# Two key blocks of attention products together, one ring of three PSUM banks, and a new table of places in the dense layer of a two-layer graph network

## The chip, the cores and the metric

The kernel runs on one core of a Trainium2 chip. Its time is device microseconds (us) for one execution. Five engines run at once and wait for each other by semaphores: TensorE (PE in the profile; its weight loads are PEld), VectorE (DVE), ScalarE (ACT), GpSimd (POOL) and SyncE (SP), which here only issues DMAs. ScalarE issues DMAs too. Each engine works through its own list of instructions strictly in the order in which the program wrote it.

## The reference, cut to what matters

Sixteen graphs of 512 nodes with 384 features and a 0/1 adjacency each; everything in float32.

```python
h = jnp.maximum(_layernorm(x, axis=-1), 0.0)
x = x + _L0_gnn_ref(h, adj, ...)      # graph layer: 12 heads, masked softmax, ELU, gate
h = jnp.maximum(_layernorm(x, axis=-1), 0.0)
x = x + _L1_gnn_ref(h, ..., adj)      # dense layer, below

q = _heads(seq_inputs @ Wq + bq)      # 6 heads of 64
k = _heads(seq_inputs @ Wk + bk)
v = _heads(seq_inputs @ Wv + bv)
scores = jnp.einsum('bhqd,bhkd->bhqk', q, k) / np.sqrt(HEAD_SIZE)
bias = jnp.where(graph_mask, 0.0, NEG)[:, None]
probs = jax.nn.softmax(scores + bias, axis=-1)
ctx = jnp.einsum('bhqk,bhkd->bhqd', probs, v)
return ctx @ Wf + bf
```

The end of the graph layer is `gate * elu(feat_out) + (1 - gate) * h + x`.

## The kernel before

The kernel has two phases, one behind the other. The graph phase (about the first 839 us) does the graph layer and stores its parts in HBM: the raw attention sums, the gate, the normalised input and the mean row. The dense phase (the rest) loads these parts, finishes the graph layer, and does the dense layer. The change is in the dense phase, but for two helpers that both phases call (`half_gate`, `blend`).

**Slots and entries.** `dense_slots` runs 17 slots. In slot c, three batches are at work at once: `att` (batch c) is in its attention, `f` (batch c+1) is normalised and turned into queries and keys, `pre` (batch c+2) has its graph layer finished. `tail` (batch c-1) ends its attention and is projected. Each engine's part is a function `slot` that loops over 12 entries `e`; an entry is one pair of heads g = e // 4 and one tile of 128 queries t = e % 4. What stands in which entry is written by hand in tables of numbers (`V_AT`, `OWN_QK_AT`, and so on), which all engines read.

**An entry on TensorE.** First `scores` (L1712 and L1713: four products of 512 columns, into `a_ps_s`). Then `turn_prob` of the key block that is four entries back (L1723: eight transposes of 128x128, into `a_ps_p`). Then `attend` of the block that is five entries back (L1736: for each of the pair's two heads a product with 64 columns of weights and 512 moving columns, one into the lower and one into the upper half of the partitions of `a_ps_o`; a float32 product of this kind gives two records, so one block gives four). Then what the tables put there: queries and keys (`front_qk`, nine products of 512 columns), values (`values`, nine of 384), the projection (`project`, nine of 384), all three at L1669 in `split_product`, and the transposes of the normalised input (`front_transpose`, L1676).

**An entry on VectorE.** Two row maxima (L1825, which also free the banks of the scores), the residual, the low halves of what the entry before produced (`fronts(att, f, e - 1)`: L410, L1809), the copy of half of the turned block (L1833), then reciprocal, scaled context (L1850) and its low half (L1856), then layer norm statistics (L343), and ELU (L332 and L336). **On ScalarE:** the high halves (L398), two exponentials (L1606), the other half of the turned block (L1612), the doubling of the keys by two DMAs (`double_keys`, L420), the context's high half, the mean row's share (`lone_share`, L301) and the exponential of ELU (L307).

**Buffers.** The transposed probabilities have two places, so a block's transposes need the copies of the block before, and its attention product must be done before the block after next is copied. The PSUM banks of queries, keys, values and transposed input are a ring of two (`a_ps_f`); the projection has a bank of its own (`a_ps_m`). There is one buffer each for the parts of `pre` (`a_raw`, `a_gate`, `a_h`), and one (`a_res`) for the sum that is stored.

**SyncE's queue** is in order too: in each slot it loads the parts of `pre`, the adjacency of `f` and the residual of `tail`, then `x` of `pre`, stores `pre`'s result, and at the end stores `tail`, for which it waits until the last residual is added. **GpSimd** does the gathering (L255 to L261), the gate (L267), the bias (L1524), the mask (L1516) and the blending (L276, L278), then the last addition (L286).

## Time and profile before

| | us |
|---|---|
| median of 3 runs (1871.91 to 1873.98) | 1872.9 |
| the profiled execution | 1874.03 |
| its span, first to last instruction | 1871.7 |
| TensorE busy in the span | 1798.7 (96%) |
| VectorE busy | 1541.3 (82%) |
| ScalarE busy | 1102.7 (59%) |
| GpSimd busy | 535.0 (29%) |
| mean granted TensorE clock | 0.994 of full |

The span and the time of the same execution differ by 2.3 us, which lie around the kernel. Busy time of TensorE is modelled at its ends, since products overlap; more telling is the distance from one start to the next, which the timeline gives. The dense phase starts with the first scores at 839 us. From there the batches follow each other in steps of 64.9, 65.6 and then, 13 times, about 63.5 us (one of 62.8), counted from the first score product of a batch to the first of the next.

### The profile page before, as it was taken

To read this page: it belongs to the slowest core of one execution; us is meant where nothing else is said; L and a number is where in the kernel's file an instruction comes from. 1 tells how busy PE (TensorE), PEld (TensorE's weight loads), DVE (VectorE), ACT (ScalarE), POOL (GpSimd) and SP (SyncE) were. 2 spreads that over 40 slices of the span, in tenths; PEclk is the share of its full clock that TensorE was granted. 3 is DMA by queue.
4 is the path that set the end of the run, shared out by engine and by line. 5 is a ranking of instruction groups with operands and counts; after the bars stand their busy time and mean duration, and the time that the engine had idled before them with its cause. 6 is when DMAs were issued, how large, how long until landed. Compare 5 with 4: busy or idle time off the path is not lost.

```text
span 1871.7 us, 30071 instructions
## 1 busy us (share of the span) xinstructions
PE 1798.7 (96%) x9360; PEld 1175.2 (63%) x9360; DVE 1541.3 (82%) x2973; ACT 1102.7 (59%) x2488; POOL 535.0 (29%) x478
## 2 busy tenths in 40 slices
PE   5999999999999999978899999999999999999999
PEld 4555555555555555536667776777677777777776
DVE  4888899998998998867688878887888888788766
ACT  4455555454554444527676766766676667676654
POOL 0000011111111011005435543654365345535110
PEclk9999999999999999989999999999999999999999
DMA  4333533344453333333442343344234523452221
GB/s 125 137 142 127 183 129 140 142 142 159 142 214 125 126 139 121 128 107 117 118 138 79 121 152 109 100 124 157 87 105 135 163 66 126 135 158 62 63 74 57
DMA packets 112321, 232.80 MB, mean 124 GB/s; under 512 B 13138, under 2 KB 75108, under 8 KB 112164
## 3 DMA queue, kind: packets, MB, share of 16 engines
q1 hardware_dynamic: 93444, 205.31, 31.8%
q10 hardware_dynamic: 18720, 25.58, 5.5%
q8 instruction: 76, 1.25, 0.3%
q14 instruction: 81, 0.66, 0.1%
HBM read 154.32 MB, written 63.95 MB: 117 GB/s over the span
## 4 chain that ended last, share of the span: by engine, by line
PE 86%; DVE 5%; issue 4%; ACT 4%; DMA 1%; POOL 0%; SPq 0%; DVEq 0%; ACTq 0%; POOLq 0%
PE g_ps_o L1119 18%; PE a_ps_f L1669 17%; PE a_ps_o L1736 10%; PE a_ps_p L1723 9%; PE g_ps_f L1000 9%; PE a_ps_m L1669 6%; PE a_ps_s L1712 5%; PE a_ps_s L1713 5%; DVE g_prob L1254 3%; PE g_ps_t L1090 3%; PE g_ps_f L1069 2%; PE a_ps_f L1676 1%; PE g_ps_f L1008 1%; ACT g_thT L877 1%; ACT g_h L844 1%
## 5 line engine op out<-in xcount | busy, mean ns | idle before, releaser
L1254 DVE SCALAR_TENSOR_TENSOR g_prob<-g_g_all,g_qb,g_adjT 128x512 f32<-128x512 f32 x768 | 539.8, 773 | 59.1 <-PE g_ps_o L1119 57.3
L1119 PE MATMUL g_ps_o<-g_prob,g_h 128*33 128x512 f32 x1536 | 378.1, 601 | 8.7 <-DVE g_prob L1254 8.7
L1825 DVE CUSTOM_DVE_ANT_0 a_prob<-a_ps_s,a_mask 128x512 f32<-128x512 f32 x384 | 250.2, 688 | 155.3 <-PE a_ps_s L1713 153.5
L1606 ACT ACTIVATE a_prob<-a_prob,a_neg_max 128x512 f32<-128x512 f32 x384 | 274.2, 715 | 154.5 <-DVE a_neg_max L1825 152.4
L1119 PEld LDWEIGHTS g_ps_o<-g_prob,g_h 128*33 128x33 f32 x1536 | 87.9, 111 | 239.6 <-issue 154.6
L1736 PE MATMUL a_ps_o<-a_probT,a_v 128*64 128x512 f32 x768 | 206.9, 617 | 0.0
L1723 PE MATMUL a_ps_p<-a_ident,a_prob 128*128 128x128 f32 x1536 | 202.1, 273 | 0.0
L1723 PEld LDWEIGHTS a_ps_p<-a_ident,a_prob 128*128 128x128 f32 x1536 | 179.4, 141 | 30.5 <-ACT a_probT L1612 2.9
L777 POOL TENSOR_TENSOR g_rstd<-g_mv,a_minus_half 128x4 f32<-128x4 f32 x16 | 19.3, 1204 | 622.2 <-DVE g_mv L1174 613.1
L398 ACT ACTIVATE a_half<-a_ps_f,a_b_cols 64x512 fp32r<-64x512 f32 x192 | 131.0, 682 | 91.4 <-PE a_ps_f L1669 86.6
L1712 PE MATMUL a_ps_s<-a_half,a_half 128*128 128x512 f32 x384 | 155.1, 404 | 8.5 <-DMA a_half<-a_half 6.4
L410 DVE SCALAR_TENSOR_TENSOR a_half<-a_ps_f,a_b_cols,a_half 64x512 fp32r<-64x512 f32 x192 | 143.7, 749 | 19.4 <-ACT a_half L398 14.5
L922 ACT ACTIVATE g_raw<-g_ps_t 128x256 f32<-128x256 f32 x96 | 37.2, 388 | 200.6 <-PE g_ps_t L1090 200.2
L1713 PE MATMUL a_ps_s<-a_half,a_half 128*128 128x512 f32 x384 | 151.9, 396 | 0.0
L1833 DVE COPY a_probT<-a_ps_p 128x512 f32<-128x512 f32 x192 | 132.1, 688 | 6.0 <-PE a_ps_p L1723 3.1
L255 POOL TENSOR_TENSOR a_raw<-a_raw 128x384 f32<-128x384 f32 x64 | 63.0, 984 | 238.7 <-DMA a_raw<-raw_scratch 238.7
L1669 PE MATMUL a_ps_f<-a_hT_hi,a_w_hi 128*128 128x512 f32 x282 | 121.1, 429 | 5.7 <-issue 5.7
L1612 ACT ACTIVATE a_probT<-a_ps_p 128x512 f32<-128x512 f32 x192 | 113.0, 588 | 7.6 <-PE a_ps_p L1723 5.3
L1669 PE MATMUL a_ps_f<-a_hT_lo,a_w_hi 128*128 128x512 f32 x282 | 111.4, 395 | 0.0
L1669 PE MATMUL a_ps_f<-a_hT_hi,a_w_lo 128*128 128x512 f32 x282 | 110.9, 393 | 0.0
L1669 PEld LDWEIGHTS a_ps_f<-a_hT_hi,a_w_hi 128*128 128x128 f32 x282 | 53.0, 188 | 88.8 <-issue 80.2
L276 POOL TENSOR_TENSOR a_raw<-a_raw,a_gate 128x384 f32<-128x384 f32 x64 | 68.5, 1070 | 112.2 <-DVE a_raw L336 111.1
(177 smaller groups left out, 3646.7 us busy)
## 6 DMA issues: line engine op xcount, KB each, us to landing
g_g_all<-g_rows_scratch SPq DMA_DIRECT2D x96, 512.0 KB, 5.8
raw_scratch<-g_raw SPq DMA_DIRECT2D x16, 794.0 KB, 3.4
a_raw<-raw_scratch SPq DMA_DIRECT2D x16, 794.0 KB, 6.1
g_xin<-x SPq DMA_DIRECT2D x16, 768.0 KB, 6.3
h_scratch<-g_h SPq DMA_DIRECT2D x16, 768.0 KB, 3.2
gate_scratch<-g_gate SPq DMA_DIRECT2D x16, 768.0 KB, 5.7
a_gate<-gate_scratch SPq DMA_DIRECT2D x16, 768.0 KB, 8.0
a_h<-h_scratch SPq DMA_DIRECT2D x16, 768.0 KB, 9.7
```

What stands on the lines that cost most here:

```text
L410: dve.scalar_tensor_tensor(out=lo[a][to, :], in0=bank[own, :], scalar=le.b_cols[own, i, g:g + 1], in1=hi[a][own, :], op0=ALU.add, op1=ALU. ...
L1000: mm = pe.matmul(out, lhs, rhs, start=n == 0, stop=n == len(terms) - 1)
L1119: pe.matmul(ps_o[pr % 2][64 * a:64 * a + GE + 1, :], h2[att.parity][:, m, h], prob[:, n % 8], start=m == 0, stop=m == NT - 1).then_inc(pro ...
L1254: dve.scalar_tensor_tensor(out=prob[:, n % 8], in0=g_all[:, g_slot(b, pr) + a], scalar=qb[p][:, m, h:h + 1], in1=adjT[p][:, m], op0=ALU.ma ...
L1606: act.activation(tile, tile, ACT.Exp, bias=neg_max[:, h, t:t + 1], scale=-1.0, accum_out=den[:, h, t:t + 1]).then_inc(exp_done.sem, 1)
L1669: mm = pe.matmul(out, lhs, rhs, start=n == 0, stop=n == len(terms) - 1)
L1712: pe.matmul(ps_s[a][:, :], q, le.k_twice[at][a][:, :], start=True, stop=False)
L1713: pe.matmul(ps_s[a][:, :], q, le.k_rest[at][a][:, :], start=False, stop=True).then_inc(score_ready.sem, 1)
L1723: mm = pe.transpose(ps_p[a][:, t * P:(t + 1) * P], prob[:, prob_slot(b, g, t, a), m * P:(m + 1) * P], ident[:, :])
L1736: pe.matmul(ps_o[64 * a:64 * a + AE, :], v[b.parity][:, m, AE * h:AE * (h + 1)], probT[:, 2 * (n % 2) + a], start=m == 0, stop=m == NT - 1 ...
L1825: dve.tensor_tensor_reduce(out=prob[:, prob_slot(b, g, t, a)], in0=ps_s[a][:, :], in1=mask[b.parity][:, t], scale=-1.0 / AE ** 0.5, scalar ...
L1833: dve.tensor_copy(probT[:, 2 * (n % 2) + 1], ps_p[1][:, :]).then_inc(probT_dve.sem, 1)
```

## The change

The attention products are no longer in every entry. In even entries TensorE does two key blocks, six and five entries back, right behind the scores and ahead of the transposes; in odd entries it does none. The projection no longer has a bank of its own: its bank becomes the third of one ring, whose order of uses is written out in `ring_uses`, and each use waits for the readers of the use three places before it. Queries, keys, values, projection, residual, statistics, shares, exponentials and ELU get new entries. SyncE stores a batch one slot later, behind the load of the parts instead of ahead of it. On GpSimd the gate, the bias and the mask, each one instruction over four tiles before, become four instructions each, with a count of the semaphore for each tile, and the mask moves behind the first two tiles' blending.

```diff
--- before.py
+++ after.py
...
     pool.sem_inc(le.alone_pool, 1)
-    pool.tensor_scalar(le.gate[:, :, :], le.gate[:, :, :], 0.5, 0.5, ALU.mult, ALU.add
-                       ).then_inc(le.gate_done.sem, 1)
+    for t in range(NT):
+        pool.tensor_scalar(le.gate[:, t], le.gate[:, t], 0.5, 0.5, ALU.mult, ALU.add).then_inc(le.gate_done.sem, 1)
 
 
 def blend(pool, le, b, t):
 
-    if t == 0:
-        pool.wait_ge(le.gate_done.sem, le.gate_done.done(b, 1))
+    pool.wait_ge(le.gate_done.sem, le.gate_done.done(b, t + 1))
...
-        front_uses = (
-            [(("hT", k), (hi_done, k + 1), (lo_done, k + 1)) for k in range(KT)]
-            + [(("qk", n), (qk_hi, 2 * n + 2), (qk_lo, 2 * n + 2)) for n in range(2 * (APAIRS - 1))]
-            + [(("v", t), (v_done, t + 1)) for t in range(NT)]
-            + [(("qk", n), (qk_hi, 2 * n + 2), (qk_lo, 2 * n + 2)) for n in range(2 * (APAIRS - 1), 2 * APAIRS)]
-        )
-        place = {use[0]: n for n, use in enumerate(front_uses)}
+        def qk_use(n):
+            return ("qk", n), (qk_hi, 2 * n + 2), (qk_lo, 2 * n + 2)
+
+        def v_use(t):
+            return ("v", t), (v_done, t + 1)
+
+        def hT_use(k):
+            return ("hT", k), (hi_done, k + 1), (lo_done, k + 1)
+
+        def out_use(t):
+            return ("out", t), (res_done, t + 1)
+
+
+        OWN, NEXT, PREVIOUS = 0, 1, -1
+        ring_uses = [
+            (OWN, qk_use(2)), (OWN, qk_use(3)), (OWN, v_use(0)), (OWN, v_use(1)), (OWN, v_use(2)),
+            (OWN, qk_use(4)), (OWN, qk_use(5)), (OWN, v_use(3)),
+            (NEXT, hT_use(0)), (NEXT, hT_use(1)), (PREVIOUS, out_use(0)), (NEXT, hT_use(2)), (PREVIOUS, out_use(1)),
+            (NEXT, qk_use(0)), (NEXT, qk_use(1)), (PREVIOUS, out_use(2)), (PREVIOUS, out_use(3)), (NEXT, qk_use(1)),
+        ]
+        ring = [*le.front_bank, ps_m]
+        assert len(ring_uses) % len(ring) == 0
+        place = {}
+        for n, (_, use) in enumerate(ring_uses):
+            place.setdefault(use[0], n)
 
         def bank(name, i):
-            return ps_f[place[(name, i)] % 2]
-
-        def wait_bank(pe, batch, name, i):
-
-            n = place[(name, i)]
-            last = n - 2 if n >= 2 else max(m for m in range(len(front_uses)) if m % 2 == n)
-            for done, count in front_uses[last][1:]:
-                pe.wait_ge(done.sem, done.done(batch, count if n >= 2 else count - done.per_batch))
+            return ring[place[(name, i)] % len(ring)]
+
+        def wait_bank(pe, att, name, i):
+
+            n = place[(name, i)] - len(ring)
+            while att.index == LAST and ring_uses[n][0] == NEXT:
+                n -= len(ring)
+            slot = att if n >= 0 else Batch(att.j, att.c - 1)
+            whose, use = ring_uses[n]
+            for done, count in use[1:]:
+                pe.wait_ge(done.sem, done.done(Batch(slot.j, slot.c + whose), count))
...
         def out_bank(b, t):
-            return last_banks[t] if b.index == LAST else ps_m
-
-        V_AT = {2: (0, 1), 3: (2, 3)}
-        OWN_QK_AT = {0: (2,), 1: (3,), 4: (4,), 5: (5,)}
-        NEXT_QK_AT = {8: (0,), 9: (1,)}
+            return last_banks[t] if b.index == LAST else bank("out", t)
+
+        V_AT = {2: (0,), 3: (1, 2), 5: (3,)}
+        OWN_QK_AT = {1: (2, 3), 4: (4,), 5: (5,)}
+        NEXT_QK_AT = {9: (0, 1)}
         TRANSPOSE_AT = {6: (0, 1), 7: (2,)}
-        PROJECT_AT = {6: 0, 7: 1, 10: 2, 11: 3}
-        RESIDUAL_AT = {7: 0, 8: 1, 11: 2}
-        LAST_RESIDUAL_AT = {11: 3}
+        PROJECT_AT = {7: 0, 8: 1, 10: 2, 11: 3}
+        RESIDUAL_AT = {8: 0, 9: 1}
+        LAST_RESIDUAL_AT = {10: 2, 11: 3}
         OWN_DOUBLE_AT = {2: 1, 6: 2}
         NEXT_DOUBLE_AT = {10: 0}
-        STATS_AT = {0: (0, 1), 2: (2, 3)}
-        SHIFT_AT = 3
-        NORM_AT = {4: (0, 1), 5: (2, 3)}
-        SHARE_AT = {1: (0, 1), 2: (2, 3)}
-        EXP_AT = (2, 3, 5, 6)
-        ELU_AT = (3, 4, 6, 7)
+        STATS_AT = {0: (0, 1), 1: (2, 3)}
+        SHIFT_AT = 2
+        NORM_AT = {3: (0, 1), 4: (2, 3)}
+        SHARE_AT = {1: (0, 1, 2, 3)}
+        EXP_AT = {3: (0, 1), 5: (2,), 8: (3,)}
+        ELU_AT = {4: (0, 1), 6: (2,), 9: (3,)}
         END = Batch(0, NBATCH - 1)
...
                 if pre is not None:
                     load_parts(sp, le, parts, pre)
+                if tail is not None and tail.index > 0:
+                    store(Batch(tail.j, tail.c - 1))
                 if f is not None:
                     load_adj(sp, le, adj, f)
...
                     store_x1(sp, le, x1, pre)
-                if tail is not None and tail.index < LAST:
-                    store(tail)
...
-                pool.tensor_scalar(mask[f.parity][:, :, :], le.adj8[:, :, :], -NEG, NEG, ALU.mult, ALU.add
-                                   ).then_inc(mask_done.sem, 1)
+                for t in range(NT):
+                    pool.tensor_scalar(mask[f.parity][:, t], le.adj8[:, t], -NEG, NEG, ALU.mult, ALU.add
+                                       ).then_inc(mask_done.sem, 1)
...
-                pool.tensor_tensor(sums(b)[:, :, :], sums(b)[:, :, :],
-                                   bf_all[:, :].unsqueeze(1).broadcast_to([P, NT, D]), ALU.add
-                                   ).then_inc(res_biased.sem, 1)
+                pool.sem_inc(alone_pool, 1)
+                for t in range(NT):
+                    pool.tensor_tensor(sums(b)[:, t], sums(b)[:, t], bf_all[:, :], ALU.add).then_inc(res_biased.sem, 1)
...
                     add_bias(att)
+                if pre is not None:
+                    blend(pool, le, pre, 0)
+                    blend(pool, le, pre, 1)
                 if f is not None:
                     make_mask(f)
                 if pre is not None:
-                    for t in range(NT):
-                        blend(pool, le, pre, t)
+                    blend(pool, le, pre, 2)
+                    blend(pool, le, pre, 3)
                     add_guest(pool, le, pre)
...
+                pe.wait_ge(res_done.sem, res_done.done(Batch(b.j, b.c - 1), NT))
...
-                pe.wait_ge(res_done.sem, res_done.done(b, t))
+                wait_bank(pe, Batch(b.j, b.c + 1), "out", t)
...
                         scores(att, e)
+                    if e % 2 == 0:
+                        for lag in (NT + 2, NT + 1):
+                            entry = entry_at(att, tail, e, lag)
+                            if entry is not None:
+                                attend(*entry)
                     entry = entry_at(att, tail, e, NT)
                     if entry is not None:
                         turn_prob(*entry)
-                    entry = entry_at(att, tail, e, NT + 1)
-                    if entry is not None:
-                        attend(*entry)
                     if tail is not None and att is not None and e in PROJECT_AT:
                         project(tail, PROJECT_AT[e])
                     if att is None and e == NT:
                         project_last(tail)
                     if att is not None:
+                        for n in OWN_QK_AT.get(e, ()):
+                            front_qk(att, n)
                         for t in V_AT.get(e, ()):
                             values(att, t)
-                        for n in OWN_QK_AT.get(e, ()):
-                            front_qk(att, n)
```

TensorE, entry 0 of a regular slot, with `a_ps_s` the scores, `a_ps_p` the transposes of probabilities, `a_ps_o` the attention products and `a_ps_f` a front bank. Before:

```order
L1712 MATMUL a_ps_s<-a_half_70,a_half_66 128x512
L1713 MATMUL a_ps_s<-a_half_72,a_half_66 128x512
L1712 MATMUL a_ps_s<-a_half_71,a_half_67 128x512
L1713 MATMUL a_ps_s<-a_half_73,a_half_67 128x512
L1723 MATMUL a_ps_p<-a_ident,a_prob 128x128 x8
L1736 MATMUL a_ps_o<-a_probT,a_v 64x512 x2
L1669 MATMUL a_ps_f<-a_hT_hi,a_w_hi_49 128x512
```

The transposes follow the scores, one block's two attention products follow them, and the query product of the own batch begins in the same entry. The same place now, with the beginning of entry 1:

```order
L1736 MATMUL a_ps_s<-a_half_70,a_half_66 128x512
L1737 MATMUL a_ps_s<-a_half_72,a_half_66 128x512
L1736 MATMUL a_ps_s<-a_half_71,a_half_67 128x512
L1737 MATMUL a_ps_s<-a_half_73,a_half_67 128x512
L1760 MATMUL a_ps_o<-a_probT,a_v 64x512 x4
L1747 MATMUL a_ps_p<-a_ident,a_prob 128x128 x8
L1736 MATMUL a_ps_s<-a_half_70,a_half_66 128x512
L1737 MATMUL a_ps_s<-a_half_72,a_half_66 128x512
L1736 MATMUL a_ps_s<-a_half_71,a_half_67 128x512
L1737 MATMUL a_ps_s<-a_half_73,a_half_67 128x512
L1747 MATMUL a_ps_p<-a_ident,a_prob 128x128 x8
L1693 MATMUL a_ps_f<-a_hT_hi,a_w_hi_49 128x512
```

Two blocks (four products) stand between scores and transposes, entry 0 has no product of the front, and entry 1 has no attention product.

SyncE, from the load of `x` to the load of the residual, where `a_guest` is the place for `x`, `a_raw`, `a_hmean`, `a_gate` and the first `a_h` loaded are the parts, and `out<-a_res` is the store of a result. Before:

```order
L231 DMA a_guest<-x 128x4x384 [waits a_elu_done]
L238 DMA x_scratch<-a_h 128x4x384 [waits a_x1_done]
L1479 DMA out<-a_res 128x4x384 [waits a_res_done]
L222 DMA a_raw<-raw_scratch 128x1588 [waits a_x1_done]
L223 DMA a_hmean<-hmean_scratch 128x384
L224 DMA a_gate<-gate_scratch 128x1536
L225 DMA a_h<-h_scratch 128x1536
L245 DMA a_adj_59<-adj 128x4x512 [waits a_mask_done]
L1473 DMA a_res<-x_scratch 128x4x384 [waits a_out_stored,a_x1_out]
```

and now:

```order
L231 DMA a_guest<-x 128x4x384 [waits a_elu_done]
L238 DMA x_scratch<-a_h 128x4x384 [waits a_x1_done]
L222 DMA a_raw<-raw_scratch 128x1588 [waits a_x1_done]
L223 DMA a_hmean<-hmean_scratch 128x384
L224 DMA a_gate<-gate_scratch 128x1536
L225 DMA a_h<-h_scratch 128x1536
L1499 DMA out<-a_res 128x4x384 [waits a_res_done]
L245 DMA a_adj_59<-adj 128x4x512 [waits a_mask_done]
L1493 DMA a_res<-x_scratch 128x4x384 [waits a_out_stored,a_x1_out]
```

The store stands behind the four loads of parts; the wait for the last residual no longer holds these back.

GpSimd, from the gate to the blending, where `a_res` is the residual and `a_mask` the mask. Before:

```order
L267 TENSOR_SCALAR a_gate<-a_gate 128x1536 [waits a_gate_in]
L1524 TENSOR_TENSOR a_res<-a_res,a_bf_all 128x1536 [waits a_res_in]
L1516 TENSOR_SCALAR a_mask_74<-a_adj_59 128x2048 [waits a_adj_in,a_max_done]
L276 TENSOR_TENSOR a_raw<-a_raw,a_gate 128x384 [waits a_elu_done,a_gate_done]
L278 TENSOR_TENSOR a_raw<-a_raw,a_h 128x384 [waits a_x1_done]
```

and now:

```order
L268 TENSOR_SCALAR a_gate<-a_gate 128x384 [waits a_gate_in]
L268 TENSOR_SCALAR a_gate<-a_gate 128x384 x3
L1547 TENSOR_TENSOR a_res<-a_res,a_bf_all 128x384 [waits a_res_in]
L1547 TENSOR_TENSOR a_res<-a_res,a_bf_all 128x384 x3
L275 TENSOR_TENSOR a_raw<-a_raw,a_gate 128x384 [waits a_elu_done,a_gate_done]
L277 TENSOR_TENSOR a_raw<-a_raw,a_h 128x384 [waits a_x1_done]
L275 TENSOR_TENSOR a_raw<-a_raw,a_gate 128x384 [waits a_elu_done,a_gate_done]
L277 TENSOR_TENSOR a_raw<-a_raw,a_h 128x384 [waits a_x1_done]
L1537 TENSOR_SCALAR a_mask_74<-a_adj_59 128x512 [waits a_adj_in,a_max_done]
L1537 TENSOR_SCALAR a_mask_74<-a_adj_59 128x512 x3
```

Three long instructions have become twelve shorter ones, and the mask comes behind the first two tiles' blending.

## Rows read from the trace of the kernel before

**Rows 1.** Busy time by stretch: us, busy time and instructions by engine, granted clock, DMA.

```profile
1414.29:1477.81 63.52, 62.81 (x331) 45.43 (x331) 52.39 (x109) 44.06 (x94) 30.57 (x28) 1.00 0.38 120
...
904.00:910.00 6.00, 6.00 (x23) 4.19 (x24) 3.68 (x10) 2.11 (x5) 0.00 (x0) 0.72 0.72 209
```

**Rows 2.** Timeline of TensorE, one entry: start us, us, engine, line, tiles, count.

```profile
1304.30 0.40 PE L1713 MATMUL a_ps_s<-a_half,a_half 128*128 128x512 f32 x1
1304.54 1.04 PE L1723 MATMUL a_ps_p<-a_ident,a_prob 128*128 128x128 f32 x8
1305.50 1.08 PE L1736 MATMUL a_ps_o<-a_probT,a_v 128*64 128x512 f32 x4
1306.51 0.44 PE L1669 MATMUL a_ps_f<-a_w_hi,a_hT_hi 128*128 128x384 f32 x1
1306.79 0.34 PE L1669 MATMUL a_ps_f<-a_w_lo,a_hT_hi 128*128 128x384 f32 x1
```

**Rows 3.** Timeline of TensorE in the last slot, without scores.

```profile
1859.21 1.09 PE L1723 MATMUL a_ps_p<-a_ident,a_prob 128*128 128x128 f32 x8
1860.23 1.94 PE L1736 MATMUL a_ps_o<-a_probT,a_v 128*64 128x512 f32 x8
1862.10 0.44 PE L1750 MATMUL a_ps_s<-a_w_hi,a_c_hi 128*128 128x384 f32 x1
```

**Rows 4.** Timeline of TensorE in the graph phase.

```profile
407.56 0.33 PE L1000 MATMUL g_ps_f<-g_w_lo,g_hT_hi 128*128 128x384 f32 x1
407.73 0.34 PE L1000 MATMUL g_ps_f<-g_w_hi,g_hT_lo 128*128 128x384 f32 x1
408.00 3.63 PE L1119 MATMUL g_ps_o<-g_prob,g_h 128*33 128x512 f32 x16
```

**Rows 5.** Timeline of TensorE, entries 6 and 8 of one slot.

```profile
1450.00 0.44 PE L1669 MATMUL a_ps_m<-a_w_hi,a_c_hi 128*128 128x384 f32 x1
...
1452.19 1.06 PE L1676 MATMUL a_ps_f<-a_ident,a_h 128*128 128x128 f32 x8 [0.36 <-issue]
...
1459.99 1.08 PE L1736 MATMUL a_ps_o<-a_probT,a_v 128*64 128x512 f32 x4
...
1461.42 0.47 PE L1669 MATMUL a_ps_f<-a_hT_hi,a_w_hi 128*128 128x512 f32 x1 [0.35 <-issue]
```

**Rows 6.** Group rows of that slot: busy us, mean ns of one.

```profile
L1606 ACT ACTIVATE a_prob<-a_prob,a_neg_max 128x512 f32<-128x512 f32 x24 | 17.1, 715 | 9.0 <-DVE a_neg_max L1825 8.9
...
L1825 DVE CUSTOM_DVE_ANT_0 a_prob<-a_ps_s,a_mask 128x512 f32<-128x512 f32 x24 | 15.6, 688 | 8.6 <-PE a_ps_s L1713 8.5
...
L1833 DVE COPY a_probT<-a_ps_p 128x512 f32<-128x512 f32 x12 | 8.3, 688 | 0.2
```

**Rows 7.** Timelines of VectorE and ScalarE in entries 0 and 1.

```profile
1418.05 1.01 DVE L343 BATCH_NORM_STATS2 a_stats<-a_h 128x6 f32<-128x384 f32 x2
...
1419.66 1.39 ACT L398 ACTIVATE a_half<-a_ps_f,a_b_cols 64x512 fp32r<-64x512 f32 x2 [1.78 <-PE a_ps_f L1669]
...
1423.73 1.11 ACT L301 ACTIVATE a_guest<-a_hmean,a_raw 128x384 f32<-128x384 f32 x2
```

**Rows 8.** Timelines of VectorE and GpSimd around ELU and the bias.

```profile
1440.50 2.18 DVE L332 SCALAR_TENSOR_TENSOR a_raw<-a_guest,a_raw 128x384 f32<-128x384 f32 x1
...
1452.85 0.56 DVE L332 SCALAR_TENSOR_TENSOR a_raw<-a_guest,a_raw 128x384 f32<-128x384 f32 x1
...
1438.76 3.51 POOL L1524 TENSOR_TENSOR a_res<-a_res,a_bf_all 128x1536 f32<-128x1536 f32 x1
```

**Rows 9.** DMA issues by line with median us to landing, of two stretches.

```profile
a_half<-a_half ACTq DMA_DIRECT2D x2, 128.0 KB, 2.3
...
a_half<-a_half ACTq DMA_DIRECT2D x2, 128.0 KB, 8.8
```

**Rows 10.** A load of SyncE in a regular slot; TensorE behind slot 0.

```profile
1479.15 0.45 SPq L222 DMA_DIRECT2D a_raw<-raw_scratch  x1
...
903.86 0.77 PE L1712 MATMUL a_ps_s<-a_half,a_half 128*128 128x512 f32 x1 [6.37 <-DMA a_half<-a_half]
```

25 lines of the change are left out of this document (13 added, 12 removed).

## The prediction

> **What bounds the kernel now.** I read the busy time by stretch first. A regular slot of the dense phase lasts 63.52 us and TensorE is busy for 62.81 of them at the full clock (1.00, 2.4 GHz), VectorE for 52.39, ScalarE for 44.06, GpSimd for 30.57 [rows 1]. So nearly all that leaves TensorE's list leaves the slot, and VectorE comes next, 11 us behind. Then the timeline of one entry, from start to start: transposes to attention products 0.96 us (1304.54 to 1305.50), one block's products 1.01, the first front product 0.28 [rows 2], where the step between two such products is 0.17 (407.56 to 407.73) [rows 4]. And last, where TensorE waits: in entry 6 nine products take 2.19 us up to the transposes, where 9 x 0.17 and the 0.11 of a first one make 1.64; in entry 8 the block of 1.01 takes 1.43 [rows 5]. These waits are 0.97 us of a slot.
>
> **The paired products.** A block costs TensorE more than its own 1.01: the product behind it is 0.11 longer, and the way in costs something. For the way in the nearest row is the graph phase's: into products of 33 columns the step is 0.27, where 0.17 is usual, so 0.10 [rows 4]; eight transposes alone are then 0.86. Two blocks now: 2 x (0.96 + 1.01 + 0.11) = 4.16 us. What two blocks cost back to back stands in the trace once, at the very end: 1.87 us (1860.23 to 1862.10), not 2.02, and eight transposes behind a block and ahead of one take 1.02 (1859.21 to 1860.23), so 0.06 more than between scores and a block [rows 3]. With the change: way in 0.10 + 1.87 + transposes behind them 0.92 + the odd entry's transposes 0.86 = 3.75. That saves 0.41 us a pair. From scores into a block no row of the dense phase goes; it may be free (then 0.51). Whether a front product right behind transposes is dearer isn't in my rows either; at the 0.11 that it is behind a block the pair saves 0.30. I take 0.41, since the way in is the same change of weight width as in the graph phase and the transposes use the full width as the products do. 16 batches of 12 blocks are 96 pairs, one of which is there already: 95 x 0.41 = 39 us, with the bounds 28 to 48.
>
> A row and a rule stand against each other here. The row: in the back-to-back stretch the third and fourth product start without a gap, 0.15 us sooner than a block that stands alone [rows 3]. The Trainium skill's "TensorE: Matmul & The Clock Gate", The mechanism, says that a weight load overlaps running products only where its row group differs; all these use all rows. By that rule the second block's loads would be exposed as the first's, a pair would save 0.26 and the whole 25 us. One row decides for 0.41; the case is the third rival below.
>
> **The waits of the ring.** The wait in entry 6 is for a bank that query product 5's readers must leave. With three banks the first transposed input waits for the readers of product 4, an entry older, and only the second for those of product 5. Without the projection and with the pair ahead it wants to start 3.8 us into entry 6, where it now wants 4.5; VectorE, if on time, has read product 5 by then (if not: below). In entry 8 query product 0 waited for the last transposed input; it moves to entry 9, one entry later. Both waits go: 0.97 x 13 regular slots = 13 us. The projection loses its own bank, but its residuals are in the entries right behind it, and the bias that these need is done near entry 4. I cost the ring itself at nothing; its cover is that VectorE is no more than an entry late.
>
> **The first slots.** Behind slot 0 TensorE sits 6.37 us for the doubled keys [rows 10]: the DMA of the doubling took 8.8 us to land, against 2.3 at the same entry of a regular slot [rows 9], since the loads of parts went out just ahead of it, with no store to hold them back. Then it works 6 us at a mean clock of 0.72, so partly at 1.2 GHz, which costs 6 x 0.28 = 1.7 us [rows 1]. The last exponential of ELU moves from entry 6 to 8 and ELU to 9, so `x` and with it the next parts are loaded behind the doubling in slot 0 too. Some wait stays, since slot 0 has no projections to hide the DMA behind: I leave 1.4 us. That gives 6.7 us.
>
> **What is added.** TensorE's entries were nearly even; now they are from 3.4 us (11) and 3.8 (0, 7) to 6.0 (1, 4, 9). In units of rows: scores 0.93 (4 x 0.24, less rounding), pair 1.97 with its way in, transposes 0.92 or 0.86, products of 512 columns 2.1, of 384 1.56 [rows 2 to 4]. Entry 0 is 3.82, 1 is 5.97, 2 is 5.39, so entry 3 begins at 15.2 and wants to transpose at 16.1. It may do so once both halves of the block of entry 2 are copied. VectorE: the transposes of entry 0 now end at 3.8 instead of 1.8, then copy, reciprocal, context and two statistics, some 2.8 us at 0.6 each step [rows 6, 7], to 6.6. Only then the row maxima of entry 1 start, which could at 4.7. ScalarE follows: two exponentials of 0.71 [rows 6], copy and context half to 9.9, four shares of 0.55 to 12, four high halves of 0.69 to 14.8 [rows 7], two exponentials and a copy to 16.9. VectorE meanwhile does the other two statistics, two maxima, four low halves and its copy, to 17.4. So TensorE waits 0.9 us in entry 3. Worked on in the same way, VectorE is 2 us late in entry 5 (two ELU tiles in entry 4 instead of one), which costs 0.3 before the pair and 0.3 before the transposed input of entry 6; from entry 7 to 11 I find no wait. New waits: 1.5 us x 15 slots = 22 us, an estimate. Its bounds: nothing, and 3.0 a slot (twice as much, if each of the six pairs finds its copy half a microsecond late).
>
> A row and a rule once more. ELU's first instruction takes 2.18 us while GpSimd is in its bias of 3.51, and 0.56 alone [rows 8]. With the bias in four pieces a VectorE instruction with two SBUF inputs waits for one piece of some 0.9 us. The Trainium skill's "SBUF — State Buffer", Who interferes with whom, says that the one that starts first holds the shared ports for its whole instruction and the other is blocked fully; by it, blending tile 0 now falls right onto ELU of tile 1 and adds up to two pieces, 1.8 us, in entry 4, half of which would reach TensorE: 13 us more, 1852. My 2 us of lateness hold one such piece.
>
> **The end and the rest.** In the last slot transposes 8 to 11 no longer alternate with blocks: block 9's transposes wait for block 8's copies, and each pair for the copy of the transposes right ahead. Five gaps of about half a copy of 0.69 [rows 6] and one block more in that slot, less what pairing already counted: +2.5 us. The parts' loads go out 1.3 us after a slot's start now (1479.15 against 1477.81) [rows 1, 10]; they then follow the stored result of `pre`, which by the moved ELU ends near 61.5 in a slot of that length. That is 1 to 2 us sooner, and GpSimd waited anyway for ScalarE's shares in entry 1: nothing. The cover is that idle GpSimd; without it the gathering would be late by the same microsecond or two. Smaller pieces on GpSimd: nothing, since it works half of the time.
>
> **Sum.** 1874.0 (the profiled execution) - 39 - 13 - 6.7 + 22 + 2.5 = 1839.8. The median of the runs lies 1.1 lower: 1839.
>
> **The rivals.**
> No new waits: the engines keep up, since they are busy for 52 and 44 of 60 us. 1839 - 22 = 1817. For it: the sums; against it: the order in entries 0 to 3 above.
> Engines late everywhere: each pair waits for a copy made 2 to 3 us before, and loses what it saves. Each even entry 0.6 us, 3.6 a slot and 54 in all, against my 22: 1871, no change. For it: VectorE's load; against it: short entries stand next to long ones.
> The second block's loads exposed: 95 x 0.15 more: 1853.
> Slower: the parts' loads meet the doubling of the keys in every slot as they did behind slot 0. The landing grows by 6.5 us [rows 9], of which my schedule covers 2.3 (issue 56.4, last landing 59.3, next scores 61.6); 4.2 and the clock's 1.7 are 5.9 a slot, x 15 = 88 us, with slot 0's 6.7 not gained either: 1839 + 88 + 7 = 1934. It decides from the point where `pre`'s result is stored before the doubling is issued, 5 us sooner than I have it; between, part of it.
> Parts no sooner: then the third edit does nothing, as I cost it.
>
> **How the numbers follow.** Forecast 0.58 (1826 to 1852), no new waits 0.16, loads exposed 0.07, engines late 0.13, slower 0.06. The range leaves out half of the late case and the slow one, and goes down to no new waits with a bit of the 48: 1813 to 1862. No change is what a measurement can't tell, within 0.2% or 3.7 us. Half of the late case is still faster, 0.05 of it lies around no change or above: faster 0.90, same 0.03, slower 0.07.
>
> **What would show it.** In the timeline a pair of 1.87 us in every even entry, and transposes of 0.92 behind it. From first score to first score about 61.6 us in regular slots. No idle time before L1700's transposes and before query product 0; idle time before the transposes of entry 3 and the pair of entry 6, ended by copies. TensorE busy in a slot down by 2.4 us. No 6 us wait behind slot 0. I am wrong if pairs take 2.0 or the odd transposes pass 0.86, if the slot is over 63, or if scores of entry 0 wait for `a_half`.

## The result, and the profile after

The changed kernel takes 1859.0 us (median of 4 runs, 1857.5 to 1860.7) where the kernel before takes 1873.4 (4 runs beside it): ratio 0.9924, interval 0.9912 to 0.9936. It is faster by 14.4 us. The forecast was 1839, 34 us faster, so the gain is less than half of it; 1859 lies inside the range of 1813 to 1862.

The profiled execution took 1860.7 us with a span of 1858.4. One regular slot of it in the view of busy time by stretch (length and busy us of TensorE, weight loads, VectorE, ScalarE, GpSimd, then the granted clock), which answers to [rows 1]:

```profile
1343.96:1406.79 62.83, 60.39 (x332) 45.34 (x332) 49.04 (x109) 43.65 (x96) 31.55 (x37) 1.00 0.41 122
```

TensorE's own work fell by 2.42 us, as forecast (2.4). The slot fell by 0.7 only: 2.44 us of it are now idle on TensorE, where 0.71 were. The timeline of TensorE says where, first in entry 3 and then in entry 6:

```profile
1359.77 0.39 PE L1737 MATMUL a_ps_s<-a_half,a_half 128*128 128x512 f32 x1
1360.80 1.29 PE L1747 MATMUL a_ps_p<-a_ident,a_prob 128*128 128x128 f32 x8 [0.64 <-ACT a_probT L1636]
...
1377.11 0.39 PE L1737 MATMUL a_ps_s<-a_half,a_half 128*128 128x512 f32 x1
1379.29 1.94 PE L1760 MATMUL a_ps_o<-a_probT,a_v 128*64 128x512 f32 x8 [1.80 <-issue]
1381.16 1.09 PE L1747 MATMUL a_ps_p<-a_ident,a_prob 128*128 128x128 f32 x8
1382.09 0.60 PE L1700 MATMUL a_ps_m<-a_ident,a_h 128*128 128x128 f32 x4
```

The pair is there and lasts 1.87 us (1379.29 to 1381.16), as the last slot of before had it [rows 3], the transposes behind it 0.93, and the transposed input follows without the wait of [rows 5]. But ahead of the pair stand 1.80 us for which the profile names no releaser. ScalarE's timeline of the same time shows what ends just before:

```profile
1374.23 0.72 ACT L1630 ACTIVATE a_prob<-a_prob,a_neg_max 128x512 f32<-128x512 f32 x1 [1.59 <-DVE a_neg_max L1851]
...
1375.78 0.60 ACT L1636 ACTIVATE a_probT<-a_ps_p 128x512 f32<-128x512 f32 x1
...
1376.27 0.71 ACT L1621 ACTIVATE a_c_hi<-a_context,a_b_cols 128x512 fp32r<-128x512 f32 x1
1376.89 0.52 ACT L306 ACTIVATE a_guest<-a_raw 128x384 f32<-128x384 f32 x1
1377.30 1.37 ACT L397 ACTIVATE a_half<-a_ps_f,a_b_cols 64x512 fp32r<-64x512 f32 x2
1378.70 0.49 ACT L1599 ACTIVATE a_v<-a_ps_f 128x384 f32<-128x384 f32 x1
```

The copies of the transposed block ended near 1376.4 (ScalarE) and 1377.1 (VectorE), when TensorE came. The pair starts 0.1 us behind `a_v`, the copy of value tile 3. `attend` waits for all four value tiles at its first block, and the change moved the last of them from entry 3 to entry 5.

The lengths of the twelve entries, from first score product to first score product, in one regular slot of each run (us; the run in the last column is told below). Slots of one run differ, mostly in entry 3:

```
entry            0    1    2    3    4    5    6    7    8    9   10   11   slot
before         5.09 5.10 6.13 6.14 5.10 5.10 6.08 5.00 5.57 5.10 4.57 4.57  63.52
after          3.74 6.01 5.37 6.00 5.90 5.44 6.47 3.80 5.47 5.91 5.37 3.36  62.83
pair only      5.90 3.85 6.93 4.93 5.90 3.86 7.44 4.85 5.98 3.86 5.37 4.42  63.28  e1
own tile       3.74 6.01 5.37 6.02 5.89 5.44 4.63 3.81 5.47 5.91 5.37 3.36  61.02  e2
no pair        2.90 7.22 4.56 6.34 5.10 6.66 4.08 5.01 4.66 7.13 4.56 4.75  62.97  e3
long pieces    3.74 6.01 5.37 6.08 5.97 5.44 8.77 3.80 5.47 5.91 5.37 3.36  65.30  e7
share in 3     3.74 6.01 5.37 5.31 5.89 5.44 5.09 3.81 5.48 5.91 5.37 3.36  60.76  e14
```

By slot, span against span: up to the first scores +1.3, slot 0 -5.0 (64.88 to 59.86), slot 1 -0.3, slots 2 to 13 together -5.5 (63.53 to 63.07 each), slot 14 -2.0, the eleven entries of slot 15 -2.8, the end +0.9; in sum -13.3. Slot 0 has lost the wait for the doubled keys [rows 10], as forecast; what waits there now is shorter:

```profile
898.72 0.66 PE L1747 MATMUL a_ps_p<-a_ident,a_prob 128*128 128x128 f32 x4 [0.88 <-DVE a_probT L1859]
900.18 0.47 PE L1736 MATMUL a_ps_s<-a_half,a_half 128*128 128x512 f32 x1 [0.80 <-DVE a_neg_max L1851]
```

### The profile page after: what moved, and what is told of

Same layout as the page of the kernel before. It is cut to its first block, busy times and chain, and to the rows that moved or that the text cites. A ratio compares the mean times of both kernels' runs of the same rounds, so it can differ in the third digit from the quotient of the medians.

```text
span 1858.4 us, 30278 instructions
## 1 busy us (share of the span) xinstructions
PE 1764.9 (95%) x9360; PEld 1173.4 (63%) x9360; DVE 1492.8 (80%) x2973; ACT 1096.8 (59%) x2488; POOL 558.7 (30%) x622
## 3 DMA queue, kind: packets, MB, share of 16 engines
q8 instruction: 76, 1.25, 0.3%
## 4 chain that ended last, share of the span: by engine, by line
PE 78%; ACT 7%; issue 6%; DVE 5%; DMA 2%; ACTq 1%; POOL 1%; SPq 0%; DVEq 0%; POOLq 0%
PE g_ps_o L1118 18%; PE a_ps_f L1693 15%; PE g_ps_f L999 9%; PE a_ps_p L1747 9%; PE a_ps_o L1760 8%; PE a_ps_s L1736 4%; PE a_ps_s L1737 4%; DVE g_prob L1253 3%; PE a_ps_m L1693 3%; PE g_ps_t L1089 3%; PE g_ps_f L1068 2%; ACT a_half L397 1%; ACT a_guest L300 1%; PE g_ps_f L1007 1%; ACT g_thT L876 1%
## 5 line engine op out<-in xcount | busy, mean ns | idle before, releaser
L1747 PEld LDWEIGHTS a_ps_p<-a_ident,a_prob 128*128 128x128 f32 x1536 | 170.9, 141 | 110.5 <-issue 47.7
L1747 PE MATMUL a_ps_p<-a_ident,a_prob 128*128 128x128 f32 x1536 | 208.4, 277 | 12.1 <-ACT a_probT L1636 10.5
L1760 PE MATMUL a_ps_o<-a_probT,a_v 128*64 128x512 f32 x768 | 187.5, 609 | 25.4 <-issue 25.0
L1760 PEld LDWEIGHTS a_ps_o<-a_probT,a_v 128*64 128x64 f32 x768 | 48.2, 137 | 114.4 <-issue 106.0
L409 DVE SCALAR_TENSOR_TENSOR a_half<-a_ps_f,a_b_cols,a_half 64x512 fp32r<-64x512 f32 x130 | 97.4, 749 | 16.4 <-ACT a_half L397 12.8
L397 ACT ACTIVATE a_half<-a_ps_f,a_b_cols 64x512 fp32r<-64x512 f32 x130 | 88.4, 680 | 4.8 <-PE a_ps_f L438 2.4
L255 POOL TENSOR_TENSOR a_raw<-a_raw 128x384 f32<-128x384 f32 x64 | 58.4, 913 | 100.3 <-DMA a_raw<-raw_scratch 100.3
L1736 PEld LDWEIGHTS a_ps_s<-a_half,a_half 128*128 128x128 f32 x384 | 72.4, 189 | 20.9 <-issue 6.2
L1089 PEld LDWEIGHTS g_ps_t<-a_ident,g_oT 128*128 128x128 f32 x384 | 41.3, 140 | 68.8 <-issue 67.0
L1737 PEld LDWEIGHTS a_ps_s<-a_half,a_half 128*128 128x128 f32 x384 | 72.8, 189 | 9.9
```

What stands on the lines that cost most here:

```text
L1736: pe.matmul(ps_s[a][:, :], q, le.k_twice[at][a][:, :], start=True, stop=False)
L1737: pe.matmul(ps_s[a][:, :], q, le.k_rest[at][a][:, :], start=False, stop=True).then_inc(score_ready.sem, 1)
L1747: mm = pe.transpose(ps_p[a][:, t * P:(t + 1) * P], prob[:, prob_slot(b, g, t, a), m * P:(m + 1) * P], ident[:, :])
L1760: pe.matmul(ps_o[64 * a:64 * a + AE, :], v[b.parity][:, m, AE * h:AE * (h + 1)], probT[:, 2 * (n % 2) + a], start=m == 0, stop=m == NT - 1 ...
```

## The experiments

Ratios are to the kernel before, run on the same chip; medians of 4 to 11 runs. Differences from the changed kernel are between medians of runs made apart; taken by the ratios instead they come out within 1.5 us of the same.

**e1: the pair alone**, in the kernel before.

```diff
+                    if e % 2 == 0:
+                        for lag in (NT + 2, NT + 1):
+                            entry = entry_at(att, tail, e, lag)
+                            if entry is not None:
+                                attend(*entry)
                     entry = entry_at(att, tail, e, NT)
                     if entry is not None:
                         turn_prob(*entry)
-                    entry = entry_at(att, tail, e, NT + 1)
-                    if entry is not None:
-                        attend(*entry)
```

> The kernel before with one part of the change alone: the attention products of two key blocks together in even entries. Table, two-bank ring and everything else are those of before, so the value tiles are still made in entries 2 and 3. Theory (the prediction's sum with its first term right): 96 pairs less one that stays at the end save 0.41 us each, so 1873.4 - 39 = 1834 us, less up to 13 us where the longer even and shorter odd entries make transposes wait for the copies of the entry before: 1834 to 1848. Rival (the pair saves little, as it would with weight loads that are not hidden, 0.26 each): 1849 or more. Rival (the gain was eaten by the pair itself, since copies come late in odd entries): within 5 us of 1859 or more, with waits before the transposes in most odd entries.

1871.1 us, ratio 0.9995 (0.9986 to 1.0004): nothing. The theory fell, though entries 0 to 5 save 0.43, 0.41 and 0.43 us a pair of entries, and 8 and 9 save 0.8. Entries 6 and 7 lose 1.2 and 10 and 11 lose 0.7. TensorE's timeline of entries 6 and 7 and of entry 11, then its weight loads in the pair of entry 6, then VectorE's and GpSimd's work ahead of it:

```profile
1254.72 2.70 PE L1736 MATMUL a_ps_o<-a_probT,a_v 128*64 128x512 f32 x8
...
1263.79 0.41 PE L1669 MATMUL a_ps_m<-a_w_hi,a_c_hi 128*128 128x384 f32 x1 [0.81 <-DVE a_res L1865]
...
1283.76 0.41 PE L1669 MATMUL a_ps_m<-a_w_hi,a_c_hi 128*128 128x384 f32 x1 [0.81 <-DVE a_res L1865]
```

```profile
1255.63 0.19 PEld L1736 LDWEIGHTS a_ps_o<-a_probT,a_v 128*64 128x64 f32 x2 [0.71 <-ACT a_probT L1612]
1256.34 0.19 PEld L1736 LDWEIGHTS a_ps_o<-a_probT,a_v 128*64 128x64 f32 x2 [0.53 <-DVE a_probT L1835]
```

```profile
1250.66 2.13 DVE L336 SCALAR_TENSOR_TENSOR a_raw<-a_raw,a_h 128x384 f32<-128x384 f32 x1
...
1255.60 0.69 DVE L1835 COPY a_probT<-a_ps_p 128x512 f32<-128x512 f32 x1
```

```profile
1250.29 2.09 POOL L1516 TENSOR_SCALAR a_mask<-a_adj 128x2048 bf16<-128x2048 uint8 x1
```

Odd entries are 1.2 us shorter, so projections 1 and 3 come sooner to the one bank all four share, whose last reader is a residual behind two row maxima on VectorE. Each loses 0.97 us (step of 1.08 for 0.11). And the pair of entry 6 takes 2.63 us instead of 1.87. TensorE's timeline shows no idle time in it, but that of the weight loads does: the second block's first head starts at 1255.63, behind ScalarE's copy, and its second head only at 1256.34, behind VectorE's, which was done at 1256.29. VectorE is late there in part because its ELU instruction took 2.13 us beside GpSimd's long mask, where 0.56 is usual. So in the kernel before the pair meets the projections' one bank and a late VectorE. The changed kernel gives the projections other banks and also has a new table and another order on GpSimd; which of these lets the pair pay was not tested one by one.

**e2: each product waits for its own value tile**, in the changed kernel.

```diff
                 if m == 0:
                     pe.wait_ge(ctx_done.sem, ctx_done.done(b, g))
-                    pe.wait_ge(v_done.sem, v_done.done(b, NT))
+                pe.wait_ge(v_done.sem, v_done.done(b, m + 1))
```

> The changed kernel, but the attention product of key block m waits for the copy of value tile m, which is all it reads, where it waited for all four tiles. Theory (after the trace of the changed kernel): in entry 6 TensorE waits 1.8 us for ScalarE's copy of value tile 3, which stands behind the exponentials of entry 5, the high half of the context, the guest exponential and two high halves of key and query; so entry 6 falls from 6.47 to about 4.7 us in 13 slots, 25 us with the slot at the start whose clock also fell (8.40 us), and the time is 1859 - 25 = 1834 us. Rival (the wait is for VectorE's copy of the probabilities of entry 5, late behind the two ELU tiles of entry 4, as the prediction had it): that copy ends within 0.1 us of when TensorE comes to the pair, so the wait stays or only a part goes: 1855 us or more. Rival (the wait moves to the next copy on ScalarE, entry 7): 1845 to 1855.

1829.9 us, ratio 0.9772 (0.9758 to 0.9785), 29 us below the changed kernel. Entry 6 is 4.63 us and the pair starts behind the scores:

```profile
1359.36 0.39 PE L1737 MATMUL a_ps_s<-a_half,a_half 128*128 128x512 f32 x1
1359.68 1.94 PE L1760 MATMUL a_ps_o<-a_probT,a_v 128*64 128x512 f32 x8
```

**e3: e2 without the pair** (the first edit undone).

> The run before this one (each product waits for its own value tile) with the pair undone: one key block's products in each entry, behind the transposes, as in the kernel before; ring of three banks, new table and sooner loads stay. Theory: the pair is worth 0.41 us, 95 times, so this is 39 us above the run with pairs and own value tiles, about 1871 us if that takes 1834; waits before the transposes of entry 3 go, since those come sooner only with the pair, and would give 10 us back: 1861 to 1873. Rival (pairs save 0.26): 25 us above. Rival (pairs worth nothing net): the same time as with pairs.

1856.1 us, ratio 0.9914 (0.9901 to 0.9928), 26 us above e2, where the expectation, worked from an assumed 1834 for e2, comes to 27 to 39. Busy times of a slot, of e3 and then of e2:

```profile
1275.02:1337.99 62.97, 62.84 (x332) 45.52 (x331) 48.59 (x109) 43.97 (x94) 31.84 (x37) 1.00 0.38 120
```

```profile
1326.20:1387.22 61.02, 60.37 (x332) 45.27 (x331) 49.08 (x109) 43.55 (x96) 31.80 (x37) 1.00 0.41 126
```

TensorE's work differs by 2.47 us for six pairs, 0.41 each, the forecast's number. The slot differs by 1.95: the rest is the wait of entry 3, which the pair uncovers. Whoever had asked only for the time would have put the pair at 0.27.

**e4: two shares in entry 4.** `SHARE_AT = {1: (0, 1), 4: (2, 3)}` in the changed kernel.

> The changed kernel, but ScalarE makes the guest shares of tiles 2 and 3 in entry 4 and not all four in entry 1. Theory (trace of the changed kernel): ScalarE has no free moment from 1351.9 to 1360.8 in a slot, and the copy that the transposes of entry 3 wait for stands behind four shares (0.51 us each) and four high halves (0.71 us each); two shares less before it bring it 1.0 us sooner, and entry 3 falls from 6.0 to 5.0-5.1 us in 14 slots: 1859 - 14 = 1845 us, if entry 6 does not get later by the two shares now in entry 4, where ScalarE idles 1.6 us. Rival (the low halves and statistics on VectorE end that wait): the exponentials of entry 2 start 1.1 us sooner only if the row maxima are there, which they are at 1357.4, and nothing changes if VectorE's own copy at 1361.3 is what TensorE needs: 1859. Rival (the shares push the wait in entry 6): 1850 to 1859.

1887.7 us, ratio 1.0085 (1.0071 to 1.0099): 29 us worse. Entry 3 stays 6.0, entry 6 is 7.53 to 10.4. GpSimd's timeline shows what I had overlooked: its queue stands on the share of tile 2.

```profile
1384.87 0.87 POOL L261 TENSOR_TENSOR a_raw<-a_raw,a_guest 128x384 f32<-128x384 f32 x1 [8.70 <-ACT a_guest L300]
1385.69 1.23 POOL L255 TENSOR_TENSOR a_raw<-a_raw 128x384 f32<-128x384 f32 x1
```

Its late pieces then lie beside VectorE's ELU (lines 331 and 335 here), whose instructions double:

```profile
1385.68 0.55 DVE L331 SCALAR_TENSOR_TENSOR a_raw<-a_guest,a_raw 128x384 f32<-128x384 f32 x1
1386.27 1.07 DVE L335 SCALAR_TENSOR_TENSOR a_raw<-a_raw,a_h 128x384 f32<-128x384 f32 x1
1387.26 1.22 DVE L331 SCALAR_TENSOR_TENSOR a_raw<-a_guest,a_raw 128x384 f32<-128x384 f32 x1
1388.51 1.11 DVE L335 SCALAR_TENSOR_TENSOR a_raw<-a_raw,a_h 128x384 f32<-128x384 f32 x1
```

So VectorE is a microsecond later, and the whole chain to `a_v` with it.

**e5: own tile, statistics in the gap, two shares in entry 4.** In entry 1 `norm_stats` stands ahead of `context_lo`, where VectorE idles 1.47 us.

> The changed kernel with each attention product waiting for its own value tile (1830 us alone), the shares of tiles 2 and 3 in entry 4, and the statistics of tiles 2 and 3 on VectorE ahead of the low half of the context in entry 1 and not behind it. Theory: the wait before the transposes of entry 3 (1.1 us) has two chains that end within 0.6 us of each other. VectorE idles 1.47 us in entry 1 for the context's high half and then makes statistics, low half, maxima and four low halves; ScalarE is behind four shares and four high halves. Moving the shares alone left entry 3 at 6.0 us; with the statistics in the idle stretch too both chains end 1 us sooner, entry 3 goes to about 5.0 us in 14 slots, entry 6 stays at 4.6 us since nothing in it waits for ScalarE any more: 1830 - 14 = 1816 us (1813 to 1820). Rival (the wait is of the banks of the transposes or of the ring, not of the copies): entry 3 stays at 6.0: 1830. Rival (the shares in entry 4 delay the copies of entries 5 and 6): above 1830.

1842.9 us, ratio 0.9839 (0.9826 to 0.9852), worse than e2. Entry 3 is 4.93 us, its wait gone; entries 6 and 7 are 1.07 and 0.9 us longer. The last rival holds, by the mechanism of e4.

**e6: ELU tiles apart.** `ELU_AT = {4: (0,), 5: (1,), 6: (2,), 9: (3,)}` in the changed kernel.

> The changed kernel with the ELU of tile 1 in entry 5 and not beside that of tile 0 in entry 4; the products still wait for all four value tiles. Theory: the chain to the wait of entry 6 begins on VectorE. The two ELU tiles of entry 4 hold up the row maxima of entry 5 by 1.6 us, ScalarE idles 1.6 us for them and then has exponentials, copy, high half, guest exponential, two high halves and the value tile in a row. One ELU tile less brings that tile's copy 1.6 us sooner, and entry 6 falls from 6.47 to 4.7-5.0 us: 1859 - 22 = 1837 us, 1835 to 1845. Rival (ScalarE's row of work is as long by itself, whatever VectorE does): 1855 or more. Rival (the second ELU tile now makes the copies of entry 6 late and the wait comes before the transposes of entry 7): 1845 to 1859.

1839.0 us, ratio 0.9835 (0.9804 to 0.9865; one of six runs took 1859.1, the others 1837.4 to 1840.5). Entry 6 is 4.92 us. The chain to the value tile begins at VectorE's two ELU tiles.

**e7: long pieces on GpSimd.** Gate, mask and bias one instruction each, and the mask again ahead of the blends: two edits in one.

> The changed kernel with GpSimd's work as in the kernel before: gate, mask and bias one instruction each over all four tiles, mask ahead of the blends; order, ring, pairs and loads stay. Theory (the prediction): the pieces bring nothing, 1857 to 1861 us, since no instruction beside them is on the path. Rival (a long instruction of GpSimd stretches what VectorE does beside it, as in the kernel before where one low half of the context took 3.85 us and 0.75 otherwise): if a bias of 3.5 us falls on VectorE's row from entry 1 to 3 or from 4 to 6, both of which end in waits of TensorE, each us there is 14 us: 1865 to 1900.

1884.2 us, ratio 1.0058 (1.0045 to 1.0071): 25 us worse. GpSimd's bias and mask, VectorE's first ELU instruction beside the mask, and TensorE at its lower level behind the wait:

```profile
1309.69 3.47 POOL L1544 TENSOR_TENSOR a_res<-a_res,a_bf_all 128x1536 f32<-128x1536 f32 x1
1313.25 1.90 POOL L1535 TENSOR_SCALAR a_mask<-a_adj 128x2048 bf16<-128x2048 uint8 x1
```

```profile
1314.35 1.20 DVE L330 SCALAR_TENSOR_TENSOR a_raw<-a_guest,a_raw 128x384 f32<-128x384 f32 x1
```

```profile
1321.50:1324.00 2.50, 0.40 (x2) 0.23 (x4) 2.50 (x6) 2.42 (x5) 0.00 (x0) 1.00 0.01 3
1324.00:1327.50 3.50, 3.50 (x12) 1.26 (x9) 0.82 (x2) 1.05 (x4) 0.00 (x0) 0.51 0.02 5
```

The long bias is over before ELU begins; what stands beside ELU is the mask, and that by its place ahead of the blends. In the one regular slot where it was all but over when ELU began (it ends at 1120.83, ELU begins at 1120.68 and takes 0.55 us) entry 6 takes 6.48 us, as in the changed kernel, with bias and gate as long as ever. As one instruction the mask takes 1.90 us; the four pieces of the changed kernel take 3.12. So the trace puts the loss on the mask's place, and no run changes the length alone.

**e8: the store behind**, as in the kernel before.

> The changed kernel with the store of a layer's result back at the end of the slot's DMA list, where it is in the kernel before, so that the loads of the next parts wait behind the last residual and start about 1 us later. Theory (the prediction): nothing, 1857 to 1861 us; the load lands at about 6.0 us into the slot and its first reader on VectorE, the ELU of tile 0, starts in entry 4, some 20 us in. Rival (the sooner load brings something, or the store that is issued behind the loads now costs something): a difference of 3 us or more to 1859 either way.

1865.8 us, ratio 0.9960 (0.9948 to 0.9971): 7 us worse than the changed kernel, in entry 3 (6.1 to 8.7 us by slot). `a_raw` takes 7.1 us to land in place of 6.0 (medians), and GpSimd reads it 8.3 to 10.2 us into a regular slot in place of 6.2 to 7.9; entry 3 is longest in the slots where it is latest. I had named the wrong first readers: they are GpSimd's gathering and ScalarE's shares, not ELU.

**e9: own tile, gap, the share of tile 3 in entry 8.**

> The changed kernel with each attention product waiting for its own value tile, the statistics of tiles 2 and 3 ahead of the low half of the context in entry 1, and the guest share of tile 3 alone moved, to entry 8 ahead of its exponential. Moving two shares to entry 4 cost 1.08 us in entry 6 and 0.9 in entry 7; one share in entry 8 has no such neighbour. Theory: both chains to the wait of entry 3 end sooner, VectorE's by 1.3 us, ScalarE's by the 0.51 us of one share, which is 0.5 of the 1.1 us that TensorE waits; so entry 3 falls from 6.0 to 5.0-5.5 us, entries 6 and 7 stay at 4.6 and 3.8: 1830 - 14 x 0.8 = 1819 us, 1813 to 1824. Rival (a copy in entry 8 or 9 comes late behind the share): entries 8 or 9 longer by up to 0.5: 1826 or more.

1899.0 us, ratio 1.0138 (1.0124 to 1.0152), entry 9 is 11 to 12.5 us. A miss, and e4 had already shown why: GpSimd waits for that share for 25.5 us, and mask, bias and blends behind it with them.

```profile
1278.62 0.86 POOL L261 TENSOR_TENSOR a_raw<-a_raw,a_guest 128x384 f32<-128x384 f32 x1 [25.52 <-ACT a_guest L300]
```

**e10: own tile and gap.**

> As the run before, but all four shares stay in entry 1: the VectorE chain to the wait of entry 3 alone is shortened, by the statistics in its idle 1.47 us. Theory (two chains, ScalarE's copy ends 0.6 us ahead of VectorE's, at 1360.7 against 1361.3): entry 3 falls by 0.5 us or so, to 5.4-5.6 us: 1830 - 7 = 1823 us. Rival (VectorE's chain is the only one): entry 3 falls to 4.93 us: 1815. Rival (ScalarE's alone): 1830.

1831.0 us, ratio 0.9770 (0.9756 to 0.9783), not to be told from e2. Entry 3 falls by 0.2 us, to 5.81. VectorE was the last by only that much; ScalarE's copy is what is left.

**e11: e1 with projection 1 in entry 8.**

> The kernel before with the pair (1871 us, the same as before) and one more edit: the second projection in entry 8 and not 7, and its residual in entry 9. Theory (trace of the kernel with the pair alone): the odd entries have become 1.2 us shorter, so the projections of entries 7 and 11 come that much sooner to the one bank that all four share, and wait 0.97 us each for VectorE's residual add of the projection before, queued behind two row maxima; this takes back 1.94 of the 2.5 us that three pairs... six pairs save in a slot. With the second projection two entries behind the first that wait goes, the one of entry 11 stays: 15 x 0.97 = 15 us less, 1856 us, 1852 to 1862. Rival (pairs bring nothing, and the projections' bank is not what holds): 1868 to 1874. Rival (both waits go): 1842.

1876.6 us, ratio 1.0021 (1.0012 to 1.0030): the theory fell. Entry 7 loses the projection (1.56 us) and the wait for the residual (0.97), yet is only 1.06 us shorter (3.79): TensorE comes sooner to the ring of two and waits there, ahead of the transposed input. Entry 8 is longer by the projection that moved (5.99 to 7.54 us).

```profile
1267.10 0.63 PE L1676 MATMUL a_ps_f<-a_ident,a_h 128*128 128x128 f32 x4 [1.35 <-issue]
```

**e12: own tile with long pieces.**

> The changed kernel with each product waiting for its own value tile, and GpSimd's gate, mask and bias as one long instruction each, which in the changed kernel as it stands cost 25 us: there a long mask stood beside the first ELU instruction (1.20 us for 0.56), the value tile's copy came 0.85 us later, TensorE's wait in entry 6 grew from 1.8 to 2.7 us, and the clock granted fell to 0.51 for the next 3.5 us. Theory: without that wait nothing of this is on the path, 1830 to 1834 us. Rival (long pieces cost by themselves, wherever VectorE works beside them): 1840 or more, with the loss in other entries.

1840.8 us, ratio 0.9825 (0.9811 to 0.9838), 11 us above e2: the loss comes without the value tile's wait too, as the rival had it. Its cause, length by itself, is not shown: again it is the mask that lies beside ELU (1.37 us for 0.56 in the slot shown), and in the one regular slot where it does not, entry 6 is 4.64 us, as in e2. The wait is now ahead of the second transposed input of entry 6, whose bank VectorE reads late:

```profile
1369.60 0.60 PE L1698 MATMUL a_ps_m<-a_ident,a_h 128*128 128x128 f32 x4
1370.87 0.63 PE L1698 MATMUL a_ps_f<-a_ident,a_h 128*128 128x128 f32 x4 [0.67 <-issue]
```

**e13: the value copy first** on ScalarE, ahead of the two high halves of entry 5's query product; the wait for all tiles stays.

> The changed kernel (products wait for all four value tiles, ELU tiles together) with one thing moved: on ScalarE the copy of value tile 3 stands ahead of the two high halves of the query product of entry 5, not behind them. Theory (the copy's place in the row is part of the wait, the lateness of the row the rest): the copy starts 1.4 us sooner, when the guest exponential ends, and entry 6 falls from 6.47 to about 5.1 us, less another 1.9 + 1.4 us in the slot at the start, whose wait falls from 2.5 to 1.1 us, too short for the clock to fall: 1859 - 13 x 1.4 - 3 = 1838 us, 1835 to 1842. Rival (the high halves that now come 0.5 us later hold the double keys or TensorE's ring bank, and the wait moves to the transposes of the next front in entry 6): 1845 to 1855. Rival (position is nothing, all of the row is late): 1857 or more.

1838.5 us, ratio 0.9816 (0.9802 to 0.9830). Entry 6 is 5.07 us. ScalarE, then TensorE:

```profile
1302.76 0.48 ACT L1599 ACTIVATE a_v<-a_ps_f 128x384 f32<-128x384 f32 x1
1303.13 1.38 ACT L397 ACTIVATE a_half<-a_ps_f,a_b_cols 64x512 fp32r<-64x512 f32 x2
```

```profile
1303.34 1.51 PE L1763 MATMUL a_ps_o<-a_probT,a_v 128*64 128x512 f32 x6 [0.39 <-issue]
```

**e14 and e15: e10 with one share, and with two, in entry 3.** `SHARE_AT = {1: (0, 1, 2), 3: (3,)}`, and `{1: (0, 1), 3: (2, 3)}`.

> Each product waits for its own value tile, statistics in VectorE's idle stretch of entry 1, and the guest share of tile 3 alone in entry 3 of ScalarE, 1363 or so where GpSimd's add of that tile stood at 1363.9, so GpSimd's row stays. Theory (ScalarE's copy is what is left of the wait of entry 3): 0.5 us of it goes, entry 3 from 5.81 to 5.3 us, 1831 - 7 = 1824 us. Rival (VectorE's or a bank's): entry 3 stays 5.8: 1831. Rival (GpSimd late beside the ELU tiles of entry 4, as with shares in entry 4): entry 6 or 7 longer by 1 us: 1838 or more.

> As the run before with tiles 2 and 3 both in entry 3. GpSimd's add of tile 2 stood at 1361.3 and will wait some 1.7 us for its share. Theory: entry 3 falls to 4.93 us, the wait is gone, 1831 - 13 = 1818 us, if GpSimd's row, 2 us late, does not come to stand beside the ELU tiles; it was idle 1.4 us ahead of the first blend, and its bias pieces end at 1370.6 where the ELU of tile 0 starts at 1370.2, so up to 1 us of ELU may be stretched twofold: 1818 to 1830. Rival (it does, in full): entry 6 or 7 up by 1 us: 1833 to 1838.

e14: 1825.2 us, ratio 0.9748 (0.9734 to 0.9762), the fastest kernel of this study, 34 us below the changed one. Entry 3 is 5.3 to 5.4 us in six of the 13 slots behind the first and 5.7 to 6.7 in the others; where it is 5.3, entry 6 takes back 0.4. e15: 1845.1 us, ratio 0.9850 (0.9836 to 0.9864): entry 3 is 4.93 but entry 6 is 6.7. ELU's two lines in a slot, of the changed kernel and of e15:

```profile
L335 DVE SCALAR_TENSOR_TENSOR a_raw<-a_raw,a_h 128x384 f32<-128x384 f32 x4 | 2.9, 730 | 0.1
...
L331 DVE SCALAR_TENSOR_TENSOR a_raw<-a_guest,a_raw 128x384 f32<-128x384 f32 x4 | 2.2, 552 | 0.0
```

```profile
L335 DVE SCALAR_TENSOR_TENSOR a_raw<-a_raw,a_h 128x384 f32<-128x384 f32 x4 | 3.6, 906 | 0.1
...
L331 DVE SCALAR_TENSOR_TENSOR a_raw<-a_guest,a_raw 128x384 f32<-128x384 f32 x4 | 3.3, 818 | 0.0
```

## Why the prediction missed

**The step that failed** is "New waits: 1.5 us x 15 slots = 22 us", in its part on entry 6: "0.3 before the pair and 0.3 before the transposed input". Measured are 1.80 before the pair, in 12 slots, 2.16 in slot 1 and 1.23 in slot 0. The sum followed the copies of the probabilities only; those are late as I worked out, and cost next to nothing (entry 6 is 4.63 us in e2 and 4.60 in slot 14, which has no ELU). It did not follow the other thing that the pair waits for. The diff moved value tile 3 two entries down, and `attend` waits for its copy, which stands on ScalarE behind seven instructions, late by VectorE's two ELU tiles. e2 shows the tile, e13 its place in the row (-20.5 us), e6 the lateness (-20). The 1.2 us that I was short by are 12 x 1.2 = 14 us of the 20.9 by which the profiled execution (1860.7) exceeds the sum (1839.8). Slot 1 adds 3.4 (65.3 us, where the forecast's terms give 62.0): its wait was 2.16 us, the clock fell behind it, and its entry 6 took 8.40 us. The first scores came 1.3 late. Entry 3 varies by slot from 6.0 to 7.0, 6.2 on average where the forecast gives 5.8, about 4 us in all.

**Right:** the pair, 0.41 (e3; work down 2.42 a slot). By the sentence of the Trainium skill's "TensorE: Matmul & The Clock Gate", The mechanism, that loads overlap only where the row group differs, the second block's loads would have been exposed and a pair worth 0.26. The pair's 1.87 us and e3's 0.41 disagree with it; the row of the last slot [rows 3] was the better guide. The ring's waits of entries 6 and 8 are gone. But I added the pair and the rest as if each stood alone: in the kernel before the pair brings nothing (e1), in the changed one with own tiles 26 us (e3). How much of that is the ring's is open, since no run has the pair and the ring without the new table. Entry 3's wait: forecast 0.9, measured 1.07 (6.00 us against the 4.93 of e5), by both chains as worked out (e10, e14). Slot 0 is 5.0 us shorter, where the forecast's terms come to 4.7 (5.0 of the wait for the keys and 1.2 of three pairs, less 1.5 of new waits); the 1.7 of the clock behind it did not come, since slot 1 has a clock drop of its own. None of the waits that I excluded, in entries 7 to 11, came. The end: +0.9, and slot 15 saves its pairs.

**Priced at nothing, and not nothing:** GpSimd's new order (e7: 25 us, e12: 11, by the mask's place) had no term at all; "Smaller pieces on GpSimd: nothing" is neither borne out nor refuted, as e7 and e12 undo both at once. "That is 1 to 2 us sooner [...]: nothing" was wrong in the changed kernel (e8: 7). I priced each edit against the kernel before; what they would do there was not run. The Trainium skill's "SBUF — State Buffer", Who interferes with whom, says that a VectorE instruction with two SBUF inputs and a reading GpSimd instruction contend for shared ports, which only one can hold; ELU at 0.55 alone and 1.07 to 1.25 beside a piece agrees. The 1.8 us that the prediction's second rule would add in entry 4 were 0.7 (1.24 for 0.56, for one instruction of four).

**Rivals.** "Engines late everywhere" (1871) has the right size of loss but the wrong place: pairs of entries 0, 2, 4, 8 and 10 wait for nothing. "No new waits" (1817) is 8 us below what e14 reaches, which still waits in entries 3 and 6. "Slower" did not come near: in nine regular slots the scores wait 0.8 us in all for the doubled keys. The view of waits of TensorE over these slots (us in all, times, longest):

```profile
PE a_ps_o L1760 <- issue: 16.2, 9, 1.8
PE a_ps_p L1747 <- ACT a_probT L1636: 6.1, 9, 1.0
PE a_ps_s L1736 <- DMA a_half<-a_half: 0.8, 2, 0.5
```

**Open:** whether entry 3's last 0.4 us can go without entry 6 paying; no run had both.

## What to carry to other kernels

When a diff moves an instruction, list every wait that names its semaphore, also the coarse ones ("all four tiles") far from the edit, and ask whether they need what they wait for; narrowing one here was worth twice the whole change. Price edits that go together as one: the pair was worth nothing in the kernel before and 26 us with the rest of the change. Undo them one at a time too: e7 undid a length and a place together, and only the trace tells which of them cost. And an idle time that the profile puts down to "issue" can be a wait: look for what ends 0.1 us ahead of it on another engine, and test it, as e2 does.

## What the runs showed of the hardware

The clock behind a wait. In the changed kernel TensorE kept 1.00 after 1.80 us of idle time in each regular slot, and fell to 0.51 (the 1.2 GHz level) in slot 1 after 2.16, with its pair at 3.50 us where 1.94 are usual. In e7 a pair behind 3.06 us of idle time took its usual 1.94 (874.64) and one behind 2.43 took 3.06 (1517.91), so the length of the wait alone does not tell. In e4 one and the same wait of 2.85 us was followed by either:

```profile
1197.13 3.68 PE L1760 MATMUL a_ps_o<-a_probT,a_v 128*64 128x512 f32 x8 [2.85 <-issue]
...
1395.33 1.94 PE L1760 MATMUL a_ps_o<-a_probT,a_v 128*64 128x512 f32 x8 [2.85 <-issue]
```

The two heads' products. A block's two products, one into the lower and one into the upper half of the partitions of one bank, take 1.01 us together when both copies are there [rows 2]. In e1, where the second head of the last block started alone at 1256.34, it lasted until the transposes at 1257.35, so 1.01 us for one product. From this I infer that the two run side by side, and one behind the other when one copy is late: 2.63 us for a pair of blocks in place of 1.87. The weight loads' timeline shows the gap (0.53 us), that of the products does not.

VectorE beside GpSimd. An ELU instruction of two SBUF inputs takes 0.55 us alone. In e7 one started at 1314.35 beside a mask that ended at 1315.15, and ended at 1315.55, 0.4 us behind it; in e1 one that started at 1250.66 ended at 1252.79, 0.4 us behind the mask's end at 1252.38. Each looks as if it did its work once GpSimd was done.
